# Constant numbers read from PSUM, and five of sixteen edge tiles fetched by TensorE

**Trace summary.** One profiled execution on the slowest core, in us unless ns is written; L12 is line 12 of the kernel. 1 busy time (PEld: TensorE's weight loads), 2 busy tenths in 40 slices (PEclk: granted clock), 3 DMA queues, 4 the chain that ended last, 5 costly groups with the idle time before them and its releaser, 6 DMA issues.

```text
span 2355.6 us, 28036 instructions
## 1 busy us (share of the span) xinstructions
PE 1527.0 (65%) x8443; PEld 1363.2 (58%) x8443; DVE 1062.7 (45%) x2213; ACT 486.8 (21%) x1153; POOL 1660.1 (70%) x1677
## 2 busy tenths in 40 slices
PE   7573333333588888764887777877858656657774
PEld 3243223322488888764777777777745436646673
DVE  6691111111587666643422222222255765455587
ACT  4000000000098676611100000000032121111120
POOL 5777777777388877872677777777517777777760
PEclk9775555555587777765755555555576886656677
DMA  8613131222111111110322232222217322323220
GB/s 280 205 28 94 24 95 32 68 41 50 25 35 40 35 36 39 38 23 10 79 58 57 58 62 59 57 58 57 44 52 254 84 72 80 77 63 86 68 68 14
DMA packets 159863, 159.27 MB, mean 68 GB/s; under 512 B 108361, under 2 KB 111993, under 8 KB 158748
## 3 DMA queue, kind: packets, MB, share of 16 engines
q0 software_dynamic: 48352, 68.42, 13.4%
q1 hardware_dynamic: 111372, 89.07, 13.3%
HBM read 118.71 MB, written 46.06 MB: 70 GB/s over the span
## 4 chain that ended last, share of the span: by engine, by line
POOL 67%; issue 19%; PE 6%; DVE 4%; DMA 4%; SPq 1%; ACT 0%; POOLq 0%; DVEq 0%; ACTq 0%
POOL flat L591 62%; POOL quiet L579 4%; DMA table<-flat 2%; PE ps L1404 1%; PE ps L1357 1%; PE ps L1657 1%; DMA flat<-table,flat 1%; PE ps L1332 1%; PE ps L1341 1%; PE ps L1601 0%; PE ps L1369 0%; DVE var L681 0%; DVE uvT L674 0%; DVE mean L672 0%; PE ps L1527 0%
## 5 line engine op out<-in xcount | busy, mean ns | idle before, releaser
L591 POOL DMA_INDIRECT flat<-table,flat x1061 | 1146.5, 1081 | 405.0 <-issue 289.1
L1404 PE MATMUL ps<-flat,oh 128*128 x1664 | 323.5, 375 | 393.4 <-DMA flat<-table,flat 367.5
L1404 PEld LDWEIGHTS ps<-flat,oh 128*128 128x128 f32 x1664 | 307.1, 285 | 420.0 <-issue 418.2
L801 DVE TENSOR_TENSOR oh<-iota_n,drel 128x1024 f32<-128x1024 f32 x156 | 190.9, 1224 | 624.7 <-PE ps L1404 424.7
L591 POOL DMA_INDIRECT flat<-table,tile_idx x359 | 348.5, 971 | 111.1 <-issue 94.2
L1369 PE MATMUL ps<-msg,oh 128*128 128x64 f32 x832 | 189.1, 421 | 121.2 <-ACT msg L1225 121.2
L1369 PEld LDWEIGHTS ps<-msg,oh 128*128 128x128 f32 x832 | 179.8, 328 | 129.7 <-issue 129.7
L1382 PE MATMUL ps<-uvT,flat 128*128 128x192 bf16 x2200 | 220.9, 271 | 17.2 <-ACT flat L1207 16.9
L1382 PEld LDWEIGHTS ps<-uvT,flat 128*128 128x128 bf16 x2200 | 215.2, 110 | 22.2 <-issue 17.5
L1527 PEld LDWEIGHTS ps<-uvT,ohT 128*128 128x128 f32 x832 | 191.0, 315 | 17.6
L840 DVE TENSOR_TENSOR flat<-flat,iota_node 128x1536 bf16<-128x1536 f32 x110 | 193.3, 1758 | 3.0
(11 more groups left out here) (321 smaller groups left out, 1514.7 us busy)
## 6 DMA issues: line engine op xcount, KB each, us to landing
table<-flat SPq DMA_DIRECT2D x52, 512.0 KB, 4.9
drow<-slot_node SPq DMA_DIRECT2D x104, 256.0 KB, 3.4
flat<-table,flat POOLq DMA_INDIRECT x1061
flat<-edge_attr_by_slot SPq DMA_DIRECT2D x52, 128.0 KB, 3.7
edge_attr_padded<-edge_attr SPq DMA_DIRECT2D x1, 6250.0 KB
flat<-table,tile_idx POOLq DMA_INDIRECT x359
flat<-tile_source SPq DMA_DIRECT2D x22, 256.0 KB, 3.3
edge_attr_by_slot<-flat SPq DMA_DIRECT2D x2, 2048.0 KB, 6.7
```

The lines of the kernel that those rows point to most:

```text
L591: nc.gpsimd.indirect_dma_start(dest(t % PLACES), None, table, at_).then_inc(tile_gat[k % TRING], 16)
L801: V.tensor_tensor(oh[:, b], iota_n[:].unsqueeze(1).broadcast_to([P, SG, P]), drel[:, g * SG:(g + 1) * SG].unsqueeze(2).broadcast_to([P, SG ...
L1404: last = T.matmul(acc[:, bass.ds(n[j] * pitch + shift, width)], oh[:, b % 2, j, :], got[:, bass.ds(place[j], width)], start=False, stop=Tr ...
```

**Starting point.**

| what | value |
|---|---|
| time, median of 3 (lowest, highest) | 2359.71 us (2354.27, 2363.16) |
| the profiled execution: its time, its span | 2357.4 us, 2355.6 us |
| busy in the span: TensorE, VectorE, ScalarE, GpSimd | 1527.0, 1062.7, 486.8, 1660.1 us |
| chain that ended last | GpSimd 67%, issue 19%, TensorE 6%, VectorE 4% |
| gathers of the mean layer | first issue 621.32 us, last 1081.04 us |
| gathers of the message layer | from 1137 to 1688 us |
| picks of the mean layer | 652.5 to 1029 us, 22 of them, 100 matmuls each |
| one-hots of a group (L801) | 156, median 1226 ns |
| compares of sources, VectorE (L840) | 110, median 1758 ns |
| addition of the three parts (L848) | 22, median 958 ns |

**Task.**

```python
h = relu(_layernorm(x)); x = x + segment_sum(h[src] @ W[etype16], dst)             # first layer
h = relu(_layernorm(x)); x = x + elu(mean(h[src]) @ W_l.T + b_l + h @ W_r.T)         # mean layer
h = relu(_layernorm(x)); m = silu([h[src], h[dst], ea] @ w1 + b1) @ w2 + b2          # message layer
x = x + _layernorm(h + silu([h, segment_sum(m, dst)] @ w3 + b3) @ w4 + b4) * gamma + beta
h = relu(_layernorm(x)); x = x + relu(_layernorm(segment_sum(attn * (h[src] @ W_r[etype8]), dst) + bias))  # attention
```

**Modification.** PICK goes from 4 to 5, with five bins of one-hots in place of seven and one set of three PSUM banks for the picked rows in place of two sets of two. A matmul with the identity copies the numbers 0 to 127 and the node numbers into PSUM, and VectorE's compares read them from there: the one-hots of the first layer from group 14 on, all of the mean and the message layer, and the sources' compares. The message layer's transposed one-hots become a tensor_tensor against a column in PSUM, and its edge-attribute transposes share one bank in place of two.

```diff
...
         low_b = sb("low_b", [P, 2, SC])
         carried = sb("carried", [P, SC])
         masked = early(P, [SC, P])
-        PICK, CH, ON_DVE = 4, 5, 3
-        BINS, BIN = 7, CH * PICK * P // 2
-        assert TN % CH == 0 and src_oh_at + BINS * BIN <= taken[0] and (2 * PICK + PICK) * P <= M * P
+        PICK, CH, ON_DVE = 5, 5, 3
+        BINS, BIN = 5, CH * PICK * P // 2
+        assert TN % CH == 0 and src_oh_at + BINS * BIN + PICK * P <= taken[0] and 2 * PICK * P <= M * P
         src_oh = flat[:, src_oh_at:src_oh_at + BINS * BIN].bitcast(bf16).rearrange("p (q t k) -> p q t k", q=BINS, t=CH)
-        src_far = uT.rearrange("p m k -> p (m k)")[:, 2 * PICK * P:3 * PICK * P].bitcast(bf16).rearrange("p (a k) -> p a k", a=CH - ON_DVE)
+        src_far = flat[:, src_oh_at + BINS * BIN:src_oh_at + BINS * BIN + PICK * P].bitcast(bf16).rearrange("p (a k) -> p a k", a=CH - ON_DVE)
         src_row = uT.rearrange("p m k -> p (m k)")[:, 0:2 * PICK * P].rearrange("p (b k) -> p b k", b=2)
         top, fore, back = [sb(name, [P, P]) for name in ("top", "fore", "back")]
         carry_f = sb("carry_f", [1, P + 1])
...
         assert ASIDE <= WIDE - W and all(room_of(n) // 512 == (room_of(n) + WIDE - 1) // 512 for n in range(NT))
         qr_ps = [ps[:, 2048 + 1024 * k:2048 + 1024 * (k + 1)].rearrange("p (q s c) -> p q s c", q=2, s=4) for k in range(2)]
         assert QR <= P
-        picked_ps = [aux[:, 1024 * q:1024 * q + 256 * PICK].rearrange("p (k c) -> p k c", k=PICK)[:, :, 0:3 * D].rearrange("p k (a d) -> p k a d", a=3)
-                     for q in range(2)]
+        picked_ps = aux[:, 0:256 * PICK].rearrange("p (k c) -> p k c", k=PICK)[:, :, 0:3 * D].rearrange("p k (a d) -> p k a d", a=3)
+        assert 256 * PICK <= 1536
+        columns_ps = (ps[:, 2560:2560 + P], aux[:, 1536:1536 + P])
+        nodes_ps = aux[:, 1536 + P:1536 + P + NT]
+        spare2 = tp[1]
+        OWN = WHOLE[0] + 2
         room = [ps[:, 2048 + 512 * k:2048 + 512 * (k + 1)] for k in range(4)]
         def tiles(x):
...
                 link(V.memset(carry_f[:], -BIG))
                 link(V.memset(carry_b[:], -BIG))
-            def onehots(g, b):
-
-                V.tensor_tensor(oh[:, b], iota_n[:].unsqueeze(1).broadcast_to([P, SG, P]), drel[:, g * SG:(g + 1) * SG].unsqueeze(2).broadcast_to([P, SG, P]),
+            def onehots(g, b, columns=iota_n):
+
+                V.tensor_tensor(oh[:, b], columns[:].unsqueeze(1).broadcast_to([P, SG, P]), drel[:, g * SG:(g + 1) * SG].unsqueeze(2).broadcast_to([P, SG, P]),
                                 ALU.is_equal).then_inc(s("oh"), 1)
             def onehots_T(k, g, b):
                 dve.wait_ge(drows[b], (k * G // 2 + 1) * 16 + (g - b) * 8)
-                V.tensor_scalar(ohT[:, b], drow[:, b], iota_p[:, 0:1], None, ALU.is_equal).then_inc(s("ohT"), 1)
+                if k == 0:
+                    V.tensor_tensor(ohT[:, b], drow[:, b], spare2[:, P:P + 1].unsqueeze(2).broadcast_to([P, SG, P]), ALU.is_equal).then_inc(s("ohT"), 1)
+                else:
+                    V.tensor_scalar(ohT[:, b], drow[:, b], iota_p[:, 0:1], None, ALU.is_equal).then_inc(s("ohT"), 1)
             def of_type0(k):
...
                 of_type0(0)
                 for g in range(G):
                     dve.wait_ge(s("used"), g + 1)
-                    onehots(g, g % 2)
+                    if g == OWN:
+                        dve.wait_ge(s("numbers"), 1)
+                    onehots(g, g % 2, columns_ps[0] if g >= OWN else iota_n)
                     if g + 1 < WHOLE[0]:
                         of_type0(g + 1)
...
                     m = TN // CH * q + c
                     dve.wait_ge(s("src_used"), m + 1)
                     V.tensor_tensor(src_oh[:, m % BINS, 0:ON_DVE, :], src_row[:, b].unsqueeze(1).broadcast_to([P, ON_DVE, PICK * P]),
-                                    iota_node[:, CH * c:CH * c + ON_DVE].unsqueeze(2).broadcast_to([P, ON_DVE, PICK * P]), ALU.is_equal).then_inc(s("src_oh"), 1)
+                                    nodes_ps[:, CH * c:CH * c + ON_DVE].unsqueeze(2).broadcast_to([P, ON_DVE, PICK * P]), ALU.is_equal).then_inc(s("src_oh"), 1)
                     dve.wait_ge(s("src_oh"), TN // CH * q + c + 1)
-            def picked(q, b):
+            def picked(q):
                 dve.wait_ge(s("src_used"), BINS + TN // CH * (q + 1))
                 first = ((q + 1) * 2 * SG + 2 * SG - PICK) % PLACES
-                V.tensor_reduce(got0[:, first:first + PICK, 0:D], picked_ps[b].rearrange("p k a d -> p k d a"), AX, ALU.add).then_inc(s("picked"), 1)
+                V.tensor_reduce(got0[:, first:first + PICK, 0:D], picked_ps.rearrange("p k a d -> p k d a"), AX, ALU.add).then_inc(s("picked"), 1)
             def mean_layer():
+                dve.wait_ge(s("numbers"), 2)
                 for i in range(G // 2):
                     q = i
                     if q < PICKS:
                         sources(q, q % 2)
                     dve.wait_ge(s("used"), G + 2 * i + 1)
-                    onehots(2 * i, 0)
+                    onehots(2 * i, 0, columns_ps[1])
                     if q < PICKS:
-                        picked(q, q % 2)
+                        picked(q)
                     dve.wait_ge(s("used"), G + 2 * i + 2)
-                    onehots(2 * i + 1, 1)
+                    onehots(2 * i + 1, 1, columns_ps[1])
             segment_bounds()
             dve.sem_inc(s("ohT"), 2)
...
                 dve.wait_ge(s("eb_ps"), g + 1)
                 onehots_T(0, g, b)
                 dve.wait_ge(s("used"), 2 * G + g + 1)
-                onehots(g, b)
+                onehots(g, b, spare2[:, 0:P])
             def step2(g, b, left):
                 if left > 1:
...
                 last.then_inc(s("edge_sum"), 1)
             dve.sem_inc(s("edge_sum"), 1)
+            dve.wait_ge(s("numbers"), 3)
             before2(0, 0)
             groups(dve, step2)
             dve.wait_ge(s("used"), 2 + 3 * G)
...
             def take_ea(g, b):
                 act.wait_ge(s("eaT_ps"), g + 3)
                 act.wait_ge(s("eb_ps"), g + 1)
-                A.copy(eaT[:, b % 2], tp[b % 2][:, 0:2 * P].rearrange("p (q k) -> p q k", q=2)).then_inc(s("eaT_sb"), 1)
+                A.copy(eaT[:, b % 2], tp[0][:, 0:2 * P].rearrange("p (q k) -> p q k", q=2)).then_inc(s("eaT_sb"), 1)
             def step2(g, b, left):
                 if left > 2:
...
                     last = T.matmul(acc[:, bass.ds(n[j] * D, D)], oh[:, b, j, :], rows_[:, j, :], start=False, stop=True, skip_group_check=True)
                 last.then_inc(s("used"), 1)
-            def pick(q, b):
-
-                pe.wait_ge(s("picked"), q + 1)
+            def pick(q):
+
+                pe.wait_ge(s("picked"), q + 2)
                 for c in range(TN // CH):
                     m = TN // CH * q + c
                     pe.wait_ge(s("src_oh"), m + 1)
...
                     for k in range(CH):
                         t = CH * c + k
                         for j in range(PICK):
-                            last = T.matmul(picked_ps[b][:, j], src_oh[:, m % BINS, k, j * P:(j + 1) * P], h_parts[:, :, t, :],
+                            last = T.matmul(picked_ps[:, j], src_oh[:, m % BINS, k, j * P:(j + 1) * P], h_parts[:, :, t, :],
                                             start=(t == 0 and j % 2 == 0), stop=(t == TN - 1), skip_group_check=True)
                     last.then_inc(s("src_used"), 1)
...
                 def step(g, b, left):
                     if l == 1 and g % 2 == 0 and g // 2 < PICKS:
-                        pick(g // 2, g // 2 % 2)
+                        pick(g // 2)
                     if l == 0 and g + 1 < WHOLE[0]:
                         typed0(g + 1)
+                    if l == 0 and g == WHOLE[0]:
+                        pe.wait_ge(s("ahead_read"), 4 * WHOLE[0] + 1)
+                        T.matmul(columns_ps[0], ident[:], iota_n[:], start=True, stop=True).then_inc(s("numbers"), 1)
                     n = slot_tiles(PE_, g)
                     place = slot_places(PE_, g)
                     pe.wait_ge(s("oh"), l * G + g + 1)
...
             pe.wait_ge(s("prep"), 3)
             node_products(aux, hT, pair("wr"))
             pe.wait_ge(s("qn"), 1)
+            T.matmul(columns_ps[1], ident[:], iota_n[:], start=True, stop=True)
+            T.matmul(nodes_ps, ident[:], iota_node[:], start=True, stop=True).then_inc(s("numbers"), 1)
             gathered_sums(1)
             node_transposes(u, *both("u", 1))
             node_products(acc, uT, pair("wl"))
...
             def ea_T(g, b):
                 pe.wait_ge(eas[b % 2], 16 + (g - b % 2) * 8)
                 for q in range(2):
-                    last = T.transpose(tp[b % 2][:, q * P:(q + 1) * P], ea[:, b % 2, q * P:(q + 1) * P], ident[:])
+                    last = T.transpose(tp[0][:, q * P:(q + 1) * P], ea[:, b % 2, q * P:(q + 1) * P], ident[:])
                 last.then_inc(s("eaT_ps"), 1)
```

(5 more changed lines are left out.)

**Forecast.** GpSimd's gather issue was taken to bound the touched layers, with TensorE bounding the mean layer after the change. Gains of 20 (first), 12 (mean) and 40 us (message layer) sum to 72 us, giving 2286 us, range 2262 to 2312.

**Effect.** The kernel now needs 5.0% less time.

The changed kernel took 2242.54 us (median of 4, 2241.17 to 2245.14) against 2361.43 us before (median of 4, 2354.27 to 2363.92): the ratio is 0.9503, 95% interval [0.9479, 0.9526]. It gains 119 us; the forecast was 2286 us with a range down to 2262 us.

What follows compares the result with a forecast made beforehand.

Steps and rivals of the forecast that it cites:

- one operand in PSUM would end it: GpSimd's gather issues: mean 1.029, 1.214 and 1.058 us in the three layers should return to the undisturbed 0.95 us.
- First and message layer: Unstretched gather issues there save 23 and 43 us; with TensorE and VectorE slack, 20 and 40 us expected.
- The mean layer: TensorE takes over the pace from GpSimd; a pair takes 18.1 us instead of 17.3; net gain about 12 us.
- one term: TensorE's pick in the mean layer: 10.81 us for 100 matmuls, so 13.5 us for 125.
- the next pick waits: Mean layer, one set of banks: TensorE's pick waits 4.6 us for VectorE's reduction, a one-hot and the first compare.
- The tail: Mean layer after the last pick: GpSimd has two groups left, 21 us; landing and last sums, 13.93 us, follow as before.
- GpSimd's rest behind the last pick: Mean layer's end: picks end 18 us later, near 1048 us; GpSimd then has 21 us left, against 53 before.
- The strongest way to end slower: Issues stay stretched, TensorE takes 20 us a pair, mean layer ends 30 us later: 2390 us; any slower result given 0.03.

**Why the prediction was wrong.**

**Main cause of the gain: the numbers in PSUM free GpSimd's issue of gathers.** The kernel went from 2361.43 to 2242.54 us. Shown: with five tiles, the three banks and all else kept, and only the comparisons' constant operand moved back to SBUF (which makes the message layer's transposed one-hots a tensor_scalar again), the kernel took 2380.36 us instead of 2242.54 us, and GpSimd's mean issue in the mean layer was 1441 ns instead of 944 ns. The operand is worth 138 us in that pair. The forecast said that issues are long beside VectorE operations that read two SBUF operands and that one operand in PSUM would end it. It had for the second half a single issue beside an add that read PSUM, thin ground, and it was right. The Trainium skill, page "SBUF — State Buffer", section "Who interferes with whom", states that a VectorE instruction with two SBUF inputs contends with a GpSimd instruction that reads SBUF, and that one with at most one SBUF input outside the two-port modes doesn't; by that rule, the traces agree, if the issue of these gathers counts as such a reading instruction: 944 ns on average with the compares at one SBUF input, 1.89 us beside a row of compares at two.

**First and message layer: right.** I forecast gains of 20 and 40 us; the traces show 20.8 and 42.3 us, and the mean issue went from 1029 and 1058 ns to 944 ns. In the message layer two kinds of compare changed together, and no run separates them; the trace before points at the one-hots: of the 52 issues over 1.05 us between 1150 and 1680 us (373 in all), 46 overlap a one-hot that reads two SBUF operands (L801) and 6 a transposed one (L807). One of the 46, VectorE and then GpSimd:

```profile
1209.76 1.23 DVE L801 TENSOR_TENSOR oh<-iota_n,drel 128x1024 f32<-128x1024 f32 x1 [3.95 <-PE ps L1369]
...
1209.97 1.83 POOL L591 DMA_INDIRECT flat<-table,flat  x1 [0.30 <-issue]
```

The slower transposed one-hots (0.74 us before, 1.21 us after) cost nothing that shows; VectorE waits for rows there, 140.4 us in all ahead of its additions.

**The mean layer is the step that failed, by the size of one term.** I said that TensorE would take over the pace there, that a pair of groups would go from 17.3 to 18.1 us, and that the layer would gain 12 us. TensorE did take over (GpSimd then waited 51.2 us for it), but a pair took 16.3 us (from 652.03 to 978.28 us in 20 pairs), and the layer gained 50.9 us. The 1.8 us over the 21 pairs are 38 us, nearly all of the miss of 39 us. The forecast also said that with one set of banks the next pick waits for VectorE's reduction, a one-hot and the first compare, 4.6 us; that was right (793.0 to 797.6 us). The tail was right too: the forecast comes to about 38 us from the last pick to the last sums, it was 37 (989.2 to 1026.2). What was wrong is the pick: 13.5 us forecast for 125 matmuls, 11.58 us measured (mean of 21). Two errors of about the same size are in it. I scaled one row, 10.81 us, that is among the slowest of its kind; the mean of the 21 picks before, 10.02 us, would have given 12.5. And I scaled it as if TensorE's clock were a property of the instruction. Before, TensorE waited 74.3 us for rows, and the clock granted over the picks' stretch was 0.81; once it waited 3.4 us, 0.92. The two stretches, before and after (the granted clock is the third number from the end):

```profile
652.50:1029.00 376.50, 326.11 (x2872) 315.03 (x2872) 259.67 (x173) 270.65 (x436) 303.05 (x264) 0.81 0.17 36
...
631.00:989.00 358.00, 341.26 (x3422) 325.93 (x3422) 309.70 (x174) 318.84 (x439) 242.72 (x268) 0.92 0.18 42
```

Rows of the kernel before had shown it: a pick at 669.11 us took 8.68 us with the clock at 1.00, one at 856.30 us, behind a wait of 2.87 us, took 10.81 us at 0.77.

```profile
667.28 2.00 PE L1404 MATMUL ps<-flat,oh 128*128 x16 [0.57 <-DVE oh L801]
669.11 8.68 PE L1382 MATMUL ps<-uvT,flat 128*128 128x192 bf16 x100
...
852.84 3.67 PE L1404 MATMUL ps<-flat,oh 128*128 x16 [2.87 <-DMA flat<-table,flat]
856.30 10.81 PE L1382 MATMUL ps<-uvT,flat 128*128 128x192 bf16 x100
```

With ten filler matmuls ahead of every second group's wait for rows in the kernel before, and nothing else changed, 12 of 21 picks took 8.41 us, and the clock over the stretch was 0.87. The two levels are 1.2 and 2.4 GHz; a mean of 0.77 is a mixture in time. The Trainium skill, page "TensorE: Matmul & The Clock Gate", Part 1, says that the throttled state is the default and activity releases it; by that rule, the traces agree, with 0.81 before, 0.87 with the filler and 0.92 after the change.

**Small slips in the working.** The pair before took 17.5 us and not 17.3 (669.11 to 1019.52 us in 20 pairs). In the mean layer GpSimd's rest behind the last pick was to shrink from 53 to 21 us and the picks to end 18 us later: that is a gain of 14 us, where I wrote 12. And 72 us off the median of 2359.71 us is 2288 us, not 2286. None of them explains the miss.

**The other side.** The strongest way to end slower had a pair at 20 us and an operand that changes nothing; neither came. But one of the two parts of the change does harm. Without the fifth tile, with everything else of the changed kernel, the time was 2230.43 us, the ratio 0.9449 [0.9421, 0.9477] against the whole change's 0.9503 [0.9479, 0.9526], and the mean layer 427.7 us instead of 442.2 us. I had forecast that freeing GpSimd would move the limit to TensorE, but not drawn that a fifth tile then loads the engine that limits. At four tiles GpSimd needs 15.5 us a pair (twelve starts 1.25 us apart and 0.5 us for the memset) and TensorE mostly about 13 to 15 (from the pick at 664.95 to the one at 677.92 us, for one), so they nearly balance; at five, GpSimd needs 14.3 and TensorE 16.3. With the numbers in SBUF, the five-tile kernel wasn't faster than the kernel before either (2380.36 us against 2359.0), though its banks and bins differ too: it has 22 fewer issues, but in a row of compares each issue, with the gap behind it, takes as long as a compare, and that grew from 1.78 to 2.18 us.

What isn't separated: the one set of banks in place of two and the five bins in place of seven, which all runs of the changed code, with four tiles and with five, have in common. Their own cost wasn't tried, so the four-tile run isn't the kernel before with the numbers in PSUM and nothing else.

**What to carry to other kernels.**

When GpSimd issues the gathers and sets the pace, and VectorE compares against a constant, try the constant in PSUM: here the issue then kept its undisturbed length (944 ns), and that was worth far more than issuing fewer of them. After such a step ask anew which engine limits, before giving the former helper more work. A TensorE duration read from a stage in which TensorE waits holds only for that stage: read its durations at the full clock and at the low one, take the mean of all its rows, and say which the stage after will have.

**What the runs showed of the hardware.**

Gathers' issues and a row of VectorE compares of two SBUF operands went in lockstep: issues started every 1.79 us beside compares of 1.78 us in the kernel before, and every 2.19 us beside compares of 2.18 us with five tiles and the numbers in SBUF, against 1.25 us undisturbed. Three issues of the kernel before:

```profile
854.79 1.49 POOL L591 DMA_INDIRECT flat<-table,flat  x1 [0.30 <-issue]
856.58 1.49 POOL L591 DMA_INDIRECT flat<-table,flat  x1 [0.30 <-issue]
858.37 1.49 POOL L591 DMA_INDIRECT flat<-table,flat  x1 [0.30 <-issue]
```

VectorE's own compares weren't longer for it (1750 to 1807 ns before, over all 110), and a one-hot took as long with its constant in PSUM (mean 1223 ns) as in SBUF (1224 ns). After the change TensorE's clock still wasn't full in all picks of the mean layer, though no pause of TensorE between 652 and 989 us was longer than 0.73 us: 9 of 21 took 10.94 or 10.95 us, the others up to 12.85 us. Two neighbours took 10.95 us and 12.13 us, with 1.00 and 0.86 granted, behind waits of 0.59 and 0.71 us. What lowers the clock there isn't explained by these rows.
